# A graph attention layer whose row additions go to the matrix engine, in one regular pipeline

**Profiler page.** The page is one execution under the profiler, slowest core; times in us unless marked ns, Lnnn a source line. Parts: engine busy times, 40 slices in busy tenths (PEclk is TensorE's granted clock), DMA queues, the critical chain, the costliest instruction groups (busy, mean ns, idle before and its releaser), DMA issues.

```text
span 864.8 us, 9646 instructions
## 1 busy us (share of the span) xinstructions
PE 522.8 (60%) x2114; PEld 354.4 (41%) x2114; DVE 593.3 (69%) x2632; ACT 534.0 (62%) x547; POOL 416.8 (48%) x456
## 2 busy tenths in 40 slices
PE   2756766686355556555576666555565764587855
PEld 1534444454034344343354444333443443365543
DVE  3447857776445677768776875778687676688886
ACT  2658878898856566656565566565565665565500
POOL 6413343431157546565544556555545646256550
PEclk9979989979555767676656766666676666655675
DMA  8999999999999999999999999999999999899420
GB/s 343 428 425 426 426 426 423 427 425 426 426 418 409 412 414 418 416 410 414 406 390 403 397 392 393 388 376 395 408 401 404 393 404 388 340 393 409 121 75 26
DMA packets 61404, 328.86 MB, mean 380 GB/s; under 512 B 11047, under 2 KB 12293, under 8 KB 27552
## 3 DMA queue, kind: packets, MB, share of 16 engines
q1 hardware_dynamic: 38016, 276.84, 78.2%
q0 software_dynamic: 18016, 42.46, 13.6%
q10 hardware_dynamic: 5312, 8.92, 2.8%
HBM read 319.88 MB, written 16.84 MB: 389 GB/s over the span
## 4 chain that ended last, share of the span: by engine, by line
DMA 60%; issue 14%; DVE 9%; ACT 7%; PE 3%; DVEq 3%; SPq 2%; POOL 2%; ACTq 0%; POOLq 0%
DMA adj_sb<-in_adj_dram 57%; ACT mask L448 6%; DMA table<-arena 4%; DVE wts L932 2%; SPq L305 2%; PE pT L639 2%; POOL rstd L354 1%; DVEq L937 1%; DVE vals L802 1%; ACT arena L475 1%; POOL arena L363 1%; DVE wts L947 1%; DVE arena L791 0%; DVE ot L958 0%; SPq L298 0%
## 5 line engine op out<-in xcount | busy, mean ns | idle before, releaser
L448 ACT ACTIVATE mask<-adj_sb 128x4096 uint8<-128x4096 int32 x127 | 459.7, 3619 | 248.6 <-DMA adj_sb<-in_adj_dram 241.0
L418 POOL DMA_INDIRECT arena<-table,idx x322 | 333.8, 1037 | 270.5 <-DVE idx L858 97.2
L639 PE MATMUL pT<-arena,wts 128*128 128x256 f32 x256 | 117.5, 638 | 144.3 <-DVE wts L947 144.2
L590 PE MATMUL packed<-mask,shifts 128*128 128x512 f16 x512 | 168.3, 468 | 14.8 <-ACT mask L448 14.8
L639 PEld LDWEIGHTS pT<-arena,wts 128*128 128x128 f32 x256 | 80.2, 328 | 163.4 <-issue 135.5
L574 PE MATMUL pz<-arena 128*128 128x256 f32 x256 | 78.4, 460 | 34.9 <-DVE arena L777 23.5
L590 PEld LDWEIGHTS packed<-mask,shifts 128*128 128x128 bf16 x512 | 59.3, 120 | 96.5 <-issue 48.1
L932 DVE SCALAR_TENSOR_TENSOR wts<-arena,att,wts 128x256 f32<-128x256 f32 x192 | 85.2, 483 | 8.1 <-issue 0.9
L629 PE MATMUL pz<-wexp,band 128*128 128x12 f32 x256 | 48.9, 323 | 48.2 <-ACT wexp L482 48.2
L574 PEld LDWEIGHTS pz<-arena 128*128 128x128 f32 x256 | 56.1, 230 | 48.6 <-DVE arena L777 27.5
L629 PEld LDWEIGHTS pz<-wexp,band 128*128 128x128 f32 x256 | 46.4, 270 | 53.6 <-ACT wexp L482 52.7
(11 more groups left out here) (103 smaller groups left out, 745.4 us busy)
## 6 DMA issues: line engine op xcount, KB each, us to landing
adj_sb<-in_adj_dram SPq DMA_DIRECT2D x256, 1024.0 KB, 15.2
table<-arena POOLq DMA_DIRECT2D x32, 258.0 KB, 6.4
xres<-in_x_dram SPq DMA_DIRECT2D x8, 1024.0 KB, 24.6
out_dram<-ot ACTq DMA_DIRECT2D x31, 256.0 KB, 8.3
arena<-table,idx POOLq DMA_INDIRECT x322, 6.3
arena<-in_L_gnn_W_dram ACTq DMA_DIRECT2D x1, 256.0 KB, 8.3
out_dram<-ot ACTq DMA_DIRECT2D x2, 128.0 KB, 1.9
arena<-in_L_gnn_b_dram ACTq DMA_DIRECT2D x1, 128.0 KB, 11.6
```

Source lines behind the costliest of these rows:

```text
L418: pool.indirect_dma_start(out=slots[:, u % 3, s, :], out_offset=None, in_=table[:, :], in_offset=bass.IndirectOffsetOnAxis(ap=idx[:, u % 2 ...
L448: nc.scalar.activation(mask[:, f % MRING, :].rearrange("p (c o) -> p o c", o=2), adj_sb[:, f % RING, :].rearrange("p (o c) -> p o c", o=2) ...
L590: last = nc.tensor.matmul(packed[k % RING][:, :], shifts[:, NJ * i + j, :], words[:, j * BW:(j + 1) * BW], start=False, stop=(i == 1 and j ...
L639: last = nc.tensor.matmul(acc[u % 2][:, t, :], wback[:, g, t * P:(t + 1) * P], slots[:, u % 3, 2 * L + g, 0:D], start=(t == 0 and g == 0), ...
```

**Timings so far.**

| what | before |
|---|---|
| time, median of 3 (us) | 867.59 (865.61 to 869.8) |
| profiled execution: time / span (us) | 866.59 / 864.8 |
| PE / DVE / ACT / POOL busy (us) | 522.8 / 593.3 / 534.0 / 416.8 |
| share of DMA in the chain that ended last | 60% |
| HBM read (MB) | 319.88 |

**Task.**

```python
h = jnp.maximum(_layernorm(x, axis=-1), 0.0)
# inside the layer, input is h:
h = jnp.tanh(input @ W + b)
inp = input @ W
e = (h @ a)[:, 0]
valid = jnp.sum(h, axis=1) != 0
mask = (adj[:M] > 0) & valid[None, :]
scores = jnp.where(mask, e[None, :], neg)
m = jnp.max(scores, axis=1, keepdims=True)
w = jnp.where(mask, jnp.exp(scores - m), 0.0)
denom = jnp.sum(w, axis=1, keepdims=True)
att = w / jnp.maximum(denom, 1e-30)
out = x + att @ inp
```

**Modification.** All four direct rows of each row go to TensorE: VectorE multiplies the identity by the weights into diagonal matrices (diagonals), and eight matmuls with them add the gathered rows into the same PSUM as the placed ones (sum_rows before sum_places). x is added in finish. The units run in one loop to the end, each weighed in the step after its own instead of two steps after, with sum_places and finish in the step after that; the order by hand for the last six is gone. Searches stand ahead of the places in VectorE's step. The pace of the scans is three halves a step.

```diff
     L = 4
+    LD = 0
     OV = K - L
...
-    CLOSING = 6
-    AT_ONCE = NU - 3
...
-        if n <= 0:
+        if n < 0:
             return EARLY * (s - 1) // (S_UNIT - 1)
-        return min(EARLY + 76 * n // 25, 118)
+        return min(max(EARLY + 1, (4050 + 300 * (n + 1)) // 100), NH)
...
-    def ready_packs(s):
-
-        return [f for f in packs(s) if f < halves(s - 1)][:2]
...
-        wts = sb("wts", [P, 4 * D + PG * 2 * P], f32)
-        part = wts[:, 0:4 * D].rearrange("p (u t d) -> p u t d", u=2, t=2)
-        wback = wts[:, 4 * D:].rearrange("p (g c) -> p g c", c=2 * P)
+        wts = sb("wts", [P, (2 * (L - LD) + 2 * PG) * P ], f32)
+        diag = wts[:, 0:2 * (L - LD) * P].rearrange("p (t s c) -> p t s c", t=2, c=P)
+        wback = wts[:, 2 * (L - LD) * P:(2 * (L - LD) + 2 * PG) * P].rearrange("p (g c) -> p g c", c=2 * P)
...
                 if u >= 3:
-                    pool.wait_ge(rows_added, u - 2)
+                    if LD:
+                        pool.wait_ge(rows_added, u - 2)
                     pool.wait_ge(acc_ready, u - 2)
...
-            for n in range(NU - CLOSING):
-                todo = list(scans(S_UNIT + n))
-                if n >= 2:
-                    weigh(n - 2)
-                for f in todo[:1]:
+            for n in range(NU + 2):
+                for f in scans(S_UNIT + n)[0:1]:
                     scan(f)
-                if n >= 3:
-                    store(n - 3)
-                for f in todo[1:]:
+                for f in scans(S_UNIT + n)[1:2]:
                     scan(f)
-
-            weigh(25)
-            scan(118)
-            scan(119)
...
-            store(29)
-            weigh(31)
-            weigh(32)
-            store(30)
-            store(31)
-            store(32)
+                if 0 <= n - 2 < NU:
+                    store(n - 2)
+                if n < NU:
+                    weigh(n)
+                for f in scans(S_UNIT + n)[2:]:
+                    scan(f)
...
-            def sum_places(u):
+            def sum_rows(u):
                 if u >= 2:
                     pe.wait_ge(ot_ready, u - 1)
+                pe.wait_ge(diag_ready, u + 1)
+                for t in range(ntiles_of(u)):
+                    for s in range(LD, L):
+                        nc.tensor.matmul(acc[u % 2][:, t, :], diag[:, t, s - LD, :], slots[:, u % 3, t * L + s, 0:D],
+                                         start=(t == 0 and s == LD), stop=False)
+
+            def sum_places(u):
                 pe.wait_ge(wback_ready, u + 1)
                 for t in range(ntiles_of(u)):
                     for g in range(PG):
                         last = nc.tensor.matmul(acc[u % 2][:, t, :], wback[:, g, t * P:(t + 1) * P],
-                                                slots[:, u % 3, 2 * L + g, 0:D], start=(t == 0 and g == 0),
+                                                slots[:, u % 3, 2 * L + g, 0:D], start=False,
...
-            for n in range(NU - CLOSING):
-                s = S_UNIT + n
-                ready = ready_packs(s)
-                if n >= 2:
-                    scores_back(n - 2)
-                prefix(n)
-                for f in ready:
+            for n in range(NU + 2):
+                if n < NU:
+                    prefix(n)
+                if 0 <= n - 2 < NU:
+                    sum_places(n - 2)
+                if 0 <= n - 1 < NU:
+                    scores_back(n - 1)
+                if n < NU:
+                    look_up(n)
+                for f in packs(S_UNIT + n)[0:1]:
                     pack(f)
-                look_up(n)
-                if n >= 2:
-                    weights_out(n - 2)
-                    sum_places(n - 2)
-                for f in packs(s)[len(ready):]:
+                for f in packs(S_UNIT + n)[1:2]:
                     pack(f)
-
-            scores_back(25)
-            prefix(27)
-            pack(116)
-            weights_out(25)
-            pack(117)
...
-            weights_out(31)
-            scores_back(32)
-            sum_places(31)
-            weights_out(32)
-            sum_places(32)
+                if n - 1 == NU - 1:
+                    count_losses()
+                if 0 <= n - 1 < NU:
+                    weights_out(n - 1)
+                    sum_rows(n - 1)
+                for f in packs(S_UNIT + n)[2:]:
+                    pack(f)
...
-                if unit_of(a) >= AT_ONCE:
-                    set_rows(unit_of(a))
...
-                if unit_of(a) >= AT_ONCE:
-                    set_over(unit_of(a))
-
-            def set_rows(u):
-                a, nt = first_tile(u), ntiles_of(u)
-                v.tensor_scalar(idx[:, u % 2, 0:nt * L].rearrange("p (t s) -> p t s", t=nt), lists[:, a:a + nt, 0:L],
-                                -1.0, float(N), op0=ALU.mult, op1=ALU.add).then_inc(idx_rows, 1)
-
-            def set_over(u):
+
+            def row_slots(u):
                 a, nt = first_tile(u), ntiles_of(u)
                 v.tensor_scalar(over[:, a:a + nt], found[:, a:a + nt], -float(L), 0.0, op0=ALU.add, op1=ALU.max)\
                  .then_inc(over_ready, 1)
-
-            def row_slots(u):
-                set_over(u)
-                set_rows(u)
+                v.tensor_scalar(idx[:, u % 2, 0:nt * L].rearrange("p (t s) -> p t s", t=nt), lists[:, a:a + nt, 0:L],
+                                -1.0, float(N), op0=ALU.mult, op1=ALU.add).then_inc(idx_rows, 1)
...
+            def diagonals(u):
+                nt = ntiles_of(u)
+                dve.wait_ge(w_ready, u + 1)
+                v.tensor_tensor(diag[:, 0:nt, :, :], ident[:, :].unsqueeze(1).unsqueeze(1).broadcast_to([P, nt, L - LD, P]),
+                                wexp[:, 0:nt, LD:L].unsqueeze(3).broadcast_to([P, nt, L - LD, P]), op=ALU.mult)\
+                 .then_inc(diag_ready, 1)
+                v.tensor_scalar(dmax[:, 0:nt], den[:, 0:nt], 1e-30, None, op0=ALU.max)
+                v.drain()
+                v.reciprocal(rden[:, u % 2, 0:nt], dmax[:, 0:nt])
+                if LD:
+                    v.drain()
+                    v.tensor_tensor(att[:, 0:nt, 0:LD], wexp[:, 0:nt, 0:LD],
+                                    rden[:, u % 2, 0:nt].unsqueeze(2).broadcast_to([P, nt, LD]), op=ALU.mult)
+                v.drain()
+
             def add_rows(u):
                 a, nt = first_tile(u), ntiles_of(u)
-                dve.wait_ge(w_ready, u + 1)
-                v.tensor_scalar(dmax[:, 0:nt], den[:, 0:nt], 1e-30, None, op0=ALU.max)
-                v.drain()
-                v.reciprocal(rden[:, u % 2, 0:nt], dmax[:, 0:nt])
-                v.drain()
-                v.tensor_tensor(att[:, 0:nt, :], wexp[:, 0:nt, 0:L],
-                                rden[:, u % 2, 0:nt].unsqueeze(2).broadcast_to([P, nt, L]), op=ALU.mult)
-                v.drain()
-                for s in range(L):
+                if u >= 2:
+                    dve.wait_ge(ot_out[u % 2], 16 * (u // 2))
+                for s in range(LD):
                     for t in range(nt):
-                        last = v.scalar_tensor_tensor(part[:, u % 2, t, :], in0=slots[:, u % 3, t * L + s, 0:D],
+                        last = v.scalar_tensor_tensor(ot[:, u % 2, t, :], in0=slots[:, u % 3, t * L + s, 0:D],
                                                       scalar=att[:, t, s:s + 1],
-                                                      in1=xres[:, a + t, :] if s == 0 else part[:, u % 2, t, :],
+                                                      in1=xres[:, a + t, :] if s == 0 else ot[:, u % 2, t, :],
                                                       op0=ALU.mult, op1=ALU.add)
-                    if s < L - 1:
+                    if s < LD - 1:
                         v.drain()
...
                     last = v.scalar_tensor_tensor(ot[:, u % 2, t, :], in0=acc[u % 2][:, t, :], scalar=rden[:, u % 2, t:t + 1],
-                                                  in1=part[:, u % 2, t, :], op0=ALU.mult, op1=ALU.add)
+                                                  in1=ot[:, u % 2, t, :] if LD else xres[:, first_tile(u) + t, :], op0=ALU.mult, op1=ALU.add)
...
-            for n in range(NU - CLOSING):
-                if n >= 2:
-                    place_scores(n - 2)
-                row_slots(n)
-                if n >= 3:
-                    finish(n - 3)
-                if n >= 2:
-                    row_max(n - 2)
-                places(n)
-                if n >= 2:
-                    add_rows(n - 2)
-                place_slots(n)
-                if n >= 2:
+            for n in range(NU + 2):
+                if 0 <= n - 2 < NU:
                     place_weights(n - 2)
-                for k in finds(S_UNIT + n):
+                if n < NU:
+                    row_slots(n)
+                for k in finds(S_UNIT + n)[0:1]:
                     find(k)
-
-            place_scores(25)
-            row_slots(27)
-            finish(24)
-            row_max(25)
```

(104 more changed lines are left out.)

**Effect.** The kernel now needs 1.2% less time.

With the change the kernel takes 858.26 us (855.73 to 859.67, four runs). The kernel before took 868.37 us in the four runs made beside them. The ratio is 0.9884, 95% interval 0.9848 to 0.992: faster by about 1.2%. In the profiled executions the span went from 864.8 to 854.0 us.

A forecast was written before the change was run, and what follows sets the result against it. The prediction took transfers of adj to bound the middle and the tail to set the end: last half near 806 us, then a 62 us tail against 59 before, giving 870 us, range 856 to 890.

The forecast's parts named there:

- The middle stays bound by the transfers of adj: Middle: transfers of adj take about 19.5 us a step, PE's 11.7 us become 17 to 19, just under them.
- the middle could only hold or get worse: Middle: the change leaves the transferred bytes as they are, so no gain was expected there.
- The last half lands near 806 us: End of the transfers: 130 GB/s over 800 to 820 us are 2.6 MB, so the last half lands near 806 us.
- not 59: Kernel before: the tail behind the last half's landing was put at 59 us, with DVE at 16.88 of 20 us.
- The tail takes 17 + 17 + 13 + 9 + 6 = 62 us at the low clock: Tail: five steps left after the last half, summed with waits to 62 us, against 59 before.
- The first step, 17 us in the sum: Tail: first of five steps counted after the last half's landing, given 17 us.
- The second, also 17 us: Tail: second of the five steps after the last half, given 17 us.
- in place of 0.46: Added matmul records on PE: 0.46 us each at the middle's clock, 7.4 us a step for 16.
- let the clock rise in the middle: Middle: denser work on PE was expected to be granted more clock, and the middle to hold.
- The closing order interleaves the units and is worth keeping: Tail: the old closing order interleaves the units, 59 us, against 62 us for the fixed order.
- The strongest way to the other side: Tail: PE at high clock, steps shrink by a third, tail 50 us, end 859 us; faster by over 0.5%: 0.27.
- the 5 us with drains: Each step of two tiles: eight DVE row additions of 483 ns removed, with their drains about 5 us.

**Why the prediction was wrong.**

The main cause of the gain is that VectorE's additions of the last units leave the end of the kernel, in an order in which TensorE can take them almost for nothing. With the additions left out, and nothing put on TensorE in their place, the old order took 858.48 us (three of four additions gone in the last eight units) and the new order 857.44 us (the same in the last four), so those additions cost 8.5 and 9.7 us at the end of the two orders. Both kernels leave out work that the result needs. The change takes 858.26 us with all rows summed. Each of its two parts alone won nothing: the rows moved to TensorE in the old order made the kernel 0.75% slower (873.59 us), and the new order with the rows on VectorE changed nothing (867.12 us, ratio 0.9994).

The new order scans the last halves of adj as they land, but has a longer way behind them: 53.1 us with VectorE's additions on it, against 42.1 us in the old order. Without most of the last additions that way was 44.3 us, and with the diagonal matmuls in their place 46.6 us. The matmuls aren't off the path: they are 17.7 us of those 46.6. But while TensorE did the sums of a two-tile unit (814.0 to 821.8 us), VectorE did the weights, the search and the preparation of the next unit, which in the new order alone come behind its additions, and waited for only 0.4 us. In the next unit it waited 3.3 us for a small matmul (the prefix) queued behind the diagonal ones.

The forecast was 870 us, 46% for slower, with a range from 856 that holds the measured 858.26; the direction was wrong.

- *The middle stays bound by the transfers of adj although TensorE's 11.7 us of a step become 17 to 19.* The bound was right, the term too large: over 500 to 580 us the DMA engines are busy throughout and TensorE at 63.39 of 80 us, 15.5 us of a 19.5 us step. That the middle could only hold or get worse did not come out: over 320 to 740 us the rate was 407 GB/s against 400, and half 116 was scanned from 736.0 us on against 741.5. That is one profiled execution each, and its cause is open.
- *The last half lands near 806 us, in the changed kernel as before.* The changed kernel's last part landed at 805.4 us, but the agreement is luck. The 806 were read from the transfer rate of the kernel before, where that part landed at 813.0 us. So the kernel before had 51.9 us behind the landing, not 59.
- *The tail takes 17 + 17 + 13 + 9 + 6 = 62 us at the low clock.* This is the step that failed. From the landing at 805.4 us to the end of the span it was 48.6 us. By the exponentials, which come once a step, 6.1 us went to the first, then 12.2, 12.8, 8.5, and 9.0 to the end. Two sizes were off. The first step, 17 us in the sum, lay mostly before the landing: it ran from 796.9 to 811.5 us, as in the regular order the units keep up with the scans. The second, also 17 us, took 12.2: the 16 diagonal records of the units in this stretch took 5.71 and 6.61 us, 0.36 to 0.41 us each in place of 0.46. The prediction let the clock rise in the middle and kept it low in the tail, where the kernel before had 0.59 with TensorE busy 16.91 of 20 us; with the added matmuls it was 0.80 from 807 us to the end.
- *The closing order interleaves the units and is worth keeping.* It was worth 23 us to a kernel with a lag of two steps: run regularly to the end that one took 890.49 us. But it had a price that the prediction didn't see: scans stood behind exponentials that waited 5.39, 8.06 and 5.47 us for VectorE. The first wait held back the buffer of the last transfers, which were issued 6.7 us later than in the changed kernel. The others held back the last scans, which ended at 822.7 us, 9.7 us behind the landing.
- *The strongest way to the other side: the high clock through the tail, 50 us of tail, 859 us.* That came to pass in size, 48.6 us and 858.26. It was given too small a chance (by the sum itself, 806 and 50 us and the 1.8 us between span and time, it would be 858). The clock is only part of it. In the new order without the diagonals, leaving out the last additions won 8.8 us behind the last scan at nearly the same clock there (0.62 against 0.60), and those additions account for all of it on the chain of waits.

What the higher clock gave in the tail was not isolated by a run. An estimate from the chains of waits: at the 0.46 us of the middle before the change the 48 diagonal records would take 22.1 us in place of 17.7, and the placed sums took 5.45 us against 7.75 in the new order alone, together some 7 us.

Open also: of the 11.2 us of span between the new order alone (865.2) and the change (854.0), 6.5 lie behind the last scan and 4.7 ahead of it; 3.0 of those are there already when half 116 is scanned (739.0 against 736.0 us), in a stretch that transfers bound in both. Each is from one profiled execution, that of the change being the fastest of its four runs (855.73 us against a median of 858.26), and no run isolates it.

**What to carry to other kernels.**

Moving work from a full engine to a freer one pays only if the second engine can take it where little waits behind. Here the matmuls that stood ahead of the next units' look-ups in the old order made the kernel 0.75% slower, though leaving out most of the last additions there won 1.1%. At the end of the step in the new order they won 1.0% over that order alone. A change of two parts that each do nothing or harm alone can still gain together, so undo one part at a time before judging either. And read the landing of the last load from its own issue and wait, not from the transfer rate: here the rate had fallen by 802 us, the last part landed at 813.0 us mostly because its buffer came free late, and the last scan, queued behind an exponential, ended only at 822.7.

**What the runs showed of the hardware.**

TensorE's granted clock did not follow its busy share alone. Over 320 to 740 us TensorE was busy 250.85 of 420 us at a mean clock of 0.67 in the kernel before, 275.24 us at 0.65 with the new order alone, and 336.35 us at 0.76 with the diagonal matmuls. Against the new order alone these are about 350 more records and 61 us more of busy time, where the records of the row sums alone are 120.3 us of it: the rest of TensorE's work got shorter by about as much as half of what was added.

Within a burst the clock rose under the sums. In the changed kernel's tail (busy us and records of PE, PEld, DVE, ACT, POOL, then the granted clock, the DMA share and GB/s), during the first diagonal records of a unit and then during its placed ones:

```profile
814.00:816.00 2.00, 2.00 (x6) 1.64 (x7) 1.80 (x12) 0.00 (x0) 1.70 (x2) 0.50 0.41 104
...
820.00:822.00 2.00, 2.00 (x12) 1.78 (x12) 1.46 (x7) 0.00 (x0) 1.27 (x2) 1.00 0.28 88
```

In the new order alone, with its own buffer for the sums, the eight chained additions of a unit took 3.8 us by the trace (four pairs 0.95 us apart, each addition 0.48 us), not the 5 us with drains that the prediction gave them. A drain behind a pair of independent additions cost next to nothing, and 0.08 us behind a single one (0.56 us apart).
